# Batch 0's chain from the softmax division to the router input in two token halves

### What is the reference?

```python
x = x + xattn(layernorm(x), ctx)             # softmax over 32 keys, 16 heads of 8
# experts, on n = layernorm(x):
xn = n * rsqrt(mean(n * n) + EPS) * norm_scale
logits = xn @ wg + bg
vals, idx = top_k(logits, 4); gates = softmax(vals)       # gate_full: (token, 16)
h = einsum('th,ehd->etd', xn, w1) + b1
a = minimum(h[..., ::2], 7); b = clip(h[..., 1::2], -7, 7)
s = a * sigmoid(1.702 * a) * (b + 1)
y = einsum('eti,eih->eth', s, w2) + b2
out = x + n + einsum('eth,te->th', y, gate_full)
```

### What does the change do?

Batch 0's division, projection, residual, moments, power, normalisation, transpose and split are each done in two halves of two token blocks, and the halves of the projection and of the transpose have a bank each. On VectorE batch 0's chain runs without the maxima of batch 1 between; these come after the low parts (two ahead of `choose`, two behind it). On GpSimd the spreading of batch 1's maxima comes after the two powers; the casts to w1h of the first eight experts move to ScalarE (`first_split`), ahead of `high_part`. All four spreads of batch 0 but the last are GpSimd's. On TensorE `scores(1)` follows the values of batch 0, and 22 warm-up matmuls in front of `odd_half(0)` become 5. In the steps, `divide`, `residual` and `choose` of batch 1 are cut into pieces laid between later steps, and ON_SCALAR has eight steps where it had seven. The diff, cut to its core:

```diff
-ON_SCALAR = (2, 4, 5, 7, 9, 11, 13)
+ON_SCALAR = (2, 3, 4, 5, 6, 9, 10, 13)
...
-        WO = [bank[4], bank[6]]
-        XNT = [bank[5], bank[1]]
-        LGP = [bank[7], bank[6]]
+        WO = [[bank[4], bank[2]], [bank[6], bank[6]]]
+        XNT = [[bank[5], bank[3]], [bank[1], bank[1]]]
+        LGP = [bank[4], bank[6]]
         GTP = [bank[7], bank[6]]
         GB = [bank[0], bank[7], bank[7]]
         BST = bank[7]
         HB = bank[2:4]
         LAST = bank[2:4]
-        HA = bank[4:6]
+        HA = [bank[5], bank[4]]
...
             def split(e):
                 if e % Q == 0:
                     pool.wait_ge(w1_in[e // Q], 16)
-                nc.gpsimd.tensor_copy(w1_of(w1h, e), w1_of(w1_sb, e)).then_inc(w1h_made, 1)
-                pool.wait_ge(w1h_made, e + 1)
+                if e < 2 * Q:
+                    pool.wait_ge(first_w1h, e + 1)
+                else:
+                    nc.gpsimd.tensor_copy(w1_of(w1h, e), w1_of(w1_sb, e)).then_inc(w1h_made, 1)
+                    pool.wait_ge(w1h_made, e - 2 * Q + 1)
                 nc.gpsimd.tensor_tensor(w1_of(w1l, e), w1_of(w1_sb, e), w1_of(w1h, e).bitcast(FP32),
                                         ALU.subtract).then_inc(w1l_made, 1)
...
-            def power_12(b):
-                pool.wait_ge(v2b_made, b + 1)
-                nc.gpsimd.tensor_tensor(r12[:, b], v2b[:, b], half[:], ALU.pow).then_inc(r12_made, 1)
+            def power_12(i):
+                b, lo, hi = NORM_STEPS[i]
+                pool.wait_ge(v2b_made, i + 1)
+                nc.gpsimd.tensor_tensor(r12[:, b, lo:hi], v2b[:, b, lo:hi], half[:, 0:hi - lo],
+                                        ALU.pow).then_inc(r12_made, 1)
...
             spread_maximum(0)
+            spread_maximum(1)
             spread_maximum(2)
             pool.wait_ge(rows_in, 32)
             add_bias(0)
-            spread_maximum(4)
             add_bias(1)
-            spread_maximum(5)
             pool.wait_ge(pk2_in, 16)
             nc.gpsimd.tensor_copy(wgs[:, 0:E], par("wg")).then_inc(wgh_made, 1)
             pool.wait_ge(wgh_made, 1)
             nc.gpsimd.tensor_scalar(b1p[:], b1_sb[:, E:2 * E], 1.0, None, ALU.add).then_inc(b1p_made, 1)
             nc.gpsimd.tensor_scalar(lmb[:], b1_sb[:, E:2 * E], -1.0, LIMIT, ALU.mult, ALU.add).then_inc(lmb_made, 1)
             split(0)
+            split(1)
             power_12(0)
-            spread_maximum(6)
-            split(1)
-            spread_maximum(7)
-            split(2)
-            split(3)
+            power_12(1)
+            for n in range(G, 2 * G):
+                spread_maximum(n)
+            for e in range(2, Q):
+                split(e)
             power_1(0)
             for e in range(Q, 9):
                 split(e)
-            power_12(1)
-            pool.wait_ge(r12_made, B)
+            power_12(2)
+            pool.wait_ge(r12_made, len(NORM_STEPS))
...
-            def divide(b):
+            def invert(b):
                 dve.wait_ge(den_psum, b + 1)
                 nc.vector.transpose(den[:], DEN[b][:]).then_inc(den_made, 1)
                 dve.wait_ge(den_made, b + 1)
                 nc.vector.reciprocal(rc[:], den[:].rearrange("p (n j d) -> p n j d", j=HG, d=HD)[:, :, :, 0]
                                      ).then_inc(rc_made, 1)
                 dve.wait_ge(rc_made, b + 1)
-                nc.vector.transpose(rs[:].rearrange("p (n t) -> p n t", t=SQ),
-                                    rc[:].unsqueeze(3).to_broadcast([P, NB, HG, HD])).then_inc(rs_made, 1)
-                dve.wait_ge(rs_made, b + 1)
+
+            def divide(i):
+                b, lo, hi = NORM_STEPS[i]
+                cols, blocks = slice(lo * P, hi * P), slice(lo * P // SQ, hi * P // SQ)
+                nc.vector.transpose(rs[:, cols].rearrange("p (n t) -> p n t", t=SQ),
+                                    rc[:, blocks].unsqueeze(3).to_broadcast([P, (hi - lo) * P // SQ, HG, HD])
+                                    ).then_inc(rs_made, 1)
+                dve.wait_ge(rs_made, i + 1)
                 dve.wait_ge(ov_psum, b + 1)
                 dve.wait_ge(q_psum, 2 + b)
-                nc.vector.tensor_tensor(oT[:, b], OV[b][:], rs[:], ALU.mult).then_inc(oT_made, 1)
-
-            def residual(b):
-
-                dve.wait_ge(wo_psum, b + 1)
...
+            def residual(i):
+                b, lo, hi = NORM_STEPS[i]
+                cols = slice(lo * P, hi * P)
+                dve.wait_ge(wo_psum, i + 1)
                 dve.wait_ge(xb_made, b + 1)
-                nc.vector.tensor_tensor(x1[:, b], WO[b][:].rearrange("p (t c) -> p t c", t=T), x_sb[:, b],
-                                        ALU.add).then_inc(x1_made, 1)
-                dve.wait_ge(x1_made, b + 1)
-                for t in range(T):
+                nc.vector.tensor_tensor(x1[:, b, lo:hi], WO[b][i % 2][:, cols].rearrange("p (t c) -> p t c", c=D),
+                                        x_sb[:, b, lo:hi], ALU.add).then_inc(x1_made, 1)
+
+            def moments_2(i):
+                b, lo, hi = NORM_STEPS[i]
+                dve.wait_ge(x1_made, i + 1)
...
+            def variances_2(i):
+                b, lo, hi = NORM_STEPS[i]
+                for t in range(lo, hi):
                     dve.wait_ge(stats2_made, b * T + t + 1)
                     nc.vector.bn_aggr(mv2[:, b, t], stats2[:, b, t]).then_inc(mv2_made, 1)
...
-                nc.vector.tensor_scalar(v2b[:, b], mv2[:, b, :, 1], 1.0 + EPS, EPS * EPS, ALU.mult,
+                dve.wait_ge(mv2_made, b * T + hi)
+
+
+                nc.vector.tensor_scalar(v2b[:, b, lo:hi], mv2[:, b, lo:hi, 1], 1.0 + EPS, EPS * EPS, ALU.mult,
                                         ALU.add).then_inc(v2b_made, 1)
-                nc.vector.tensor_scalar(v2a[:, b], mv2[:, b, :, 1], EPS, None, ALU.add).then_inc(v2a_made, 1)
-
-            def renormalise(b):
...
-            def low_part(b):
-
-                if b == 0:
+            def low_part(i):
+                b, lo, hi = NORM_STEPS[i]
+                cols = slice(lo * P, hi * P)
+                if i == 0:
                     dve.wait_ge(pk2_in, 16)
-                dve.wait_ge(xh_made, b + 1)
-                nc.vector.scalar_tensor_tensor(xlo[:, b], XNT[b][:], par("norm_scale"), xh[:, b].bitcast(FP32),
-                                               ALU.mult, ALU.subtract).then_inc(xlo_made, 1)
+                dve.wait_ge(xh_made, i + 1)
+                nc.vector.scalar_tensor_tensor(xlo[:, b, cols], XNT[b][i % 2][:, cols], par("norm_scale"),
+                                               xh[:, b, cols].bitcast(FP32), ALU.mult, ALU.subtract
+                                               ).then_inc(xlo_made, 1)
...
-            maximum(0)
-            maximum(1)
-            spread_maximum(1)
-            maximum(2)
-            maximum(3)
+            for n in range(G):
+                maximum(n)
             spread_maximum(3)
+            invert(0)
+            divide(0)
+            divide(1)
+            for i in range(2):
+                residual(i)
+                moments_2(i)
+                variances_2(i)
+            renormalise(0)
+            renormalise(1)
+            low_part(0)
+            low_part(1)
             maximum(4)
-            divide(0)
             maximum(5)
-            residual(0)
-            maximum(6)
-            renormalise(0)
-            maximum(7)
-            low_part(0)
             dve.wait_ge(rows_in, 32)
             choose(0)
+            maximum(6)
+            maximum(7)
+            find(0)
             dve.wait_ge(b1p_made, 1)
             upper(0)
             weigh(0)
             upper(1)
             gated(0)
             product(0)
-            divide(1)
             gated(1)
             step(2)
-            residual(1)
-            for n in range(3, 6):
-                step(n)
-            low_part(1)
+            invert(1)
+            step(3)
+            divide(2)
+            step(4)
+            step(5)
+            residual(2)
             step(6)
-            choose(1)
+            moments_2(2)
+            variances_2(2)
             step(7)
             step(8)
+            step(9)
+            low_part(2)
+            step(10)
+            step(11)
+            choose(1)
+            step(12)
+            find(1)
+            step(13)
             weigh(1)
-            for n in range(9, STEPS):
+            for n in range(14, STEPS):
                 step(n)
...
+            def first_split(e):
+                if e % Q == 0:
+                    act.wait_ge(w1_in[e // Q], 16)
+                nc.scalar.copy(w1_of(w1h, e), w1_of(w1_sb, e)).then_inc(first_w1h, 1)
...
-            for n in range(1, 6):
+            for n in range(1, G):
                 exponential(n)
+            for e in range(2 * Q):
+                first_split(e)
             high_part(0)
+            high_part(1)
+            exponential(4)
+            exponential(5)
+            choice(0)
```

(211 more changed lines are left out.)

1 line of the change is left out of this document (removed).

### What did one profiled run look like?

The page is one execution under the profiler, slowest core; times in us unless marked ns, Lnnn a source line. Parts: engine busy times, 40 slices in busy tenths (PEclk is TensorE's granted clock), DMA queues, the critical chain, the costliest instruction groups (busy, mean ns, idle before and its releaser), DMA issues. The chain is left out here.

```text
span 122.9 us, 1520 instructions
## 1 busy us (share of the span) xinstructions
PE 109.6 (89%) x446; PEld 66.4 (54%) x446; DVE 95.1 (77%) x211; ACT 54.4 (44%) x90; POOL 42.2 (34%) x69
## 2 busy tenths in 40 slices
PE   6878798938996899599979999999999999999990
PEld 2353232614844655467745764666766757667640
DVE  0594939767299947978999985788798887887882
ACT  4136651013182762598994596253342242242310
POOL 1245557796999300799990000000120000000000
PEclk9999999996899999999999999999999999999999
DMA  4679930000000199534202067243335441000002
GB/s 95 230 217 342 347 126 0 5 3 0 0 3 0 35 260 270 133 113 135 88 8 85 11 206 207 101 115 129 103 93 176 157 131 40 0 0 0 0 0 85
DMA packets 8552, 12.44 MB, mean 101 GB/s; under 512 B 1073, under 2 KB 3905, under 8 KB 8545
## 3 DMA queue, kind: packets, MB, share of 16 engines
q1 hardware_dynamic: 8256, 12.05, 32.0%
q10 hardware_dynamic: 288, 0.32, 0.8%
HBM read 11.77 MB, written 0.59 MB: 101 GB/s over the span
## 5 line engine op out<-in xcount | busy, mean ns | idle before, releaser
L959 PE MATMUL bank<-xh,w1h 128*128 128x512 f32 x64 | 35.0, 547 | 1.3 <-DVE bt L563 1.3
L733 ACT ACTIVATE ge<-bank,b_sb 128x512 f32<-128x512 f32 x32 | 21.7, 686 | 31.9 <-PE bank L963 31.7
L999 PE MATMUL bank<-sg,w_sb 128*128 128x512 f32 x62 | 31.5, 595 | 0.8 <-DVE sg L590 0.8
L960 PE MATMUL bank<-xh,w1l 128*128 128x512 f32 x64 | 25.5, 399 | 0.0
L963 PE MATMUL bank<-xlo,w1h 128*128 128x512 f32 x64 | 25.5, 398 | 0.0
L590 DVE SCALAR_TENSOR_TENSOR sg<-ge,pg 128x512 f32<-128x512 f32 x31 | 22.4, 721 | 0.6
L563 DVE TENSOR_SCALAR bt<-bank,b1p 128x512 f32<-128x512 f32 x25 | 18.7, 747 | 5.3 <-PE bank L963 5.3
L959 PEld LDWEIGHTS bank<-xh,w1h 128*128 128x128 f32 x64 | 12.2, 191 | 9.9 <-issue 4.4
L960 PEld LDWEIGHTS bank<-xh,w1l 128*128 128x128 f32 x64 | 12.2, 191 | 6.6 <-issue 5.0
L580 DVE SCALAR_TENSOR_TENSOR pg<-bt,gates 128x512 f32<-128x512 f32 x23 | 15.7, 684 | 0.0
L999 PEld LDWEIGHTS bank<-sg,w_sb 128*128 128x128 f32 x62 | 11.5, 189 | 5.4 <-issue 1.7
(11 more groups left out here) (110 smaller groups left out, 124.2 us busy)
## 6 DMA issues: line engine op xcount, KB each, us to landing
gates<-gate_rows SPq DMA_DIRECT2D x29, 256.0 KB, 3.3
w_sb<-in_w SPq DMA_DIRECT2D x4, 512.0 KB, 5.6
w_sb<-in_w SPq DMA_DIRECT2D x4, 256.0 KB, 6.0
x_sb<-in_x SPq DMA_DIRECT2D x2, 256.0 KB, 3.9
out<-o_sb SPq DMA_DIRECT2D x1, 256.0 KB, 3.5
out<-o_sb SPq DMA_DIRECT2D x2, 128.0 KB, 1.8
cx<-in_ctx ACTq DMA_DIRECT2D x1, 160.0 KB, 3.8
pk<-in_first ACTq DMA_DIRECT2D x1, 148.5 KB, 4.4
```

The source lines that it names most:

```text
L733: nc.scalar.activation(ge[n % NS][:], HA[n % 2][:], ACT.Gelu_apprx_sigmoid, bias=b1_sb[:, n % E:n % E + 1]).then_inc(ge_made, 1)
L959: nc.tensor.matmul(dst[:], high, xh[:, b], start=True, stop=False)
L960: nc.tensor.matmul(dst[:], low, xh[:, b], start=False, stop=False)
L999: nc.tensor.matmul(ACC[b][:], w2_sb[:, e], sg[n % NS][:], start=False, stop=last, skip_group_check=True).then_inc(down_done, 1)
```

### What were the times without the change?

| | |
|---|---|
| median of 3 runs | 125.45 us (124.65 to 125.81) |
| profiled execution, its own time | 124.69 us |
| its span in the trace | 122.9 us |
| TensorE (PE) busy | 109.6 us (89%) |
| VectorE (DVE) busy | 95.1 us (77%) |
| ScalarE (ACT) busy | 54.4 us (44%) |
| GpSimd (POOL) busy | 42.2 us (34%) |

### Did it help?

Change in run time: +3.2%.

The changed kernel takes 129.22 us (median of 4, 128.26 to 129.87), where the kernel before takes 125.16 us in the same comparison: a ratio of 1.0316 (95% interval 1.0221 to 1.041), 3.2% slower. Its profiled execution has a span of 126.9 us; before it was 122.9 us.

What follows compares the result with a forecast made beforehand. Bound: how early TensorE's steps run without pause, set by batch 0's chain to the gates and the holes behind it. Gates 3.6 us plus holes 2 us, less 0.6 us for clock: 5 us won, 120.4 us (117.2 to 124.2).

Steps and rivals of the forecast that it cites:

- Gates 3.6 us earlier: Batch 0's chain up to the gates: 5.6 us of savings less about 2 us given back, so gates 3.6 us earlier.
- the sum's other terms: Batch 0's chain: maxima off VectorE 1.4 us, wait for the power 0.5, normalisation 1.2, halves overlapping on three engines 1.5.
- the 1.2 us forecast: Batch 0's normalisation: 1.2 us of its 2.46 us saved, as it runs beside GpSimd's spreads before the change.
- the 2 us: Ahead of batch 0's gates: four late maxima, batch 1's exponentials and ScalarE's table load give about 2 us back.
- The 1 us for earlier denominators: Start of batch 0's chain: denominators 1 us earlier, since batch 1's scores no longer stand ahead of them.
- way to lose: Batch 1's softmax blocks TensorE before the gates, clock halves, ScalarE's upper parts stall steps: 127 us; chance of slower 0.09.
- 2 of 2.9 us of holes in 36 to 54 us: TensorE's holes behind the gates: pieces of work laid between steps win 2 us of the 2.9 us.
- 0.6 us for a lower clock: Stretch with granted clock 0.84 before: fewer warm-up matmuls lower it, costing 0.6 us.
- The change leaves the work from 76 us on as it is: From about 76 us to the end TensorE is never idle, and the change leaves that work alone; no size given.

### Why was the prediction wrong?

The prediction was 120.4 us: 3.6 us from earlier gates of batch 0 and 2 us from filled holes, less 0.6 us for the clock. Measured were 129.22 us, 4 us slower instead of 5 us faster.

**The main cause.** TensorE stops twice in the steps where it didn't before, and behind the second stop its clock falls (0.83 granted in 80 to 90 us). It waits 2.57 us for the weight split of expert 9 and 2.79 us for batch 1's base. Both are orders on another engine. GpSimd's program has expert 9's split behind a power that needs batch 1's variances, and the change, which cuts batch 1's work into pieces laid later, makes these at 56.06 us instead of 49.64. In the kernel before GpSimd waits at that power too, for 8.64 us, but the split behind it is made at 53.15 us, well ahead of its use at 60.55 us. ScalarE's program has batch 1's base behind the copy of batch 1's gates. In the kernel before three steps lay between TensorE's transposes of the gates (67.53 us) and of the base (74.76 us), time enough for ScalarE; the change puts the two back to back. The kernel before, GpSimd's power, TensorE's transposes of the gates and of the base, and ScalarE's base between:

```profile
49.72 1.04 POOL L355 TENSOR_TENSOR r<-v2b,half 128x4 f32<-128x4 f32 x1 [8.64 <-DVE v2b L499]
...
67.53 0.60 PE L926 MATMUL bank<-pk,gate 128*16 128x128 f32 x4 [0.19 <-DVE gate L556]
...
71.50 1.64 ACT L699 ACTIVATE base<-x,nmr,r1p 128x128 f32<-128x128 f32 x4
...
74.76 0.60 PE L902 MATMUL bank<-pk,base 128*128 128x128 f32 x4
```

With both orders turned round and nothing else, the kernel took 121.08 us where the changed kernel took 128.96 us on the same chip: the ratio to the kernel before went from 1.033 to 0.978. So without the two stops the change wins 2.4 us (121.08 beside 123.52) of the 5 forecast. The base alone brought it to 0.988 and the split alone to 0.992; gates made 2.5 us earlier left the wait for the base at 2.79 us. The Trainium skill, in "PSUM — Partial Sum Buffer", section "Engine vs sequencer instructions", says that the queues of ScalarE, VectorE and GpSimd are strictly first in, first out; the trace agrees, with 15.53 us in which GpSimd stood idle ahead of the power and 3.07 us in which ScalarE did ahead of the gates, each with work ready behind.

**How much is waits and how much is clock.** Spans of single executions by the granted clock, in us (the changed kernel's from both times it was run, the others all from one chip):

| kernel | granted clock: span |
|---|---|
| before | 1.000: 121.6 to 121.7; 0.986: 123.2; 0.972: 123.6 |
| changed | 0.960: 126.5, 126.6; 0.958: 126.9; 0.955: 125.6; 0.947: 127.8 to 128.1 |
| changed, ten more early warm-ups | 0.997: 122.6; 0.986: 124.2, 124.9; 0.972: 126.1 |
| changed, both orders turned | 1.000: 118.5; 0.986: 118.9; 0.972: 119.8; 0.971: 119.7 |

The changed kernel itself never ran at nearly full clock; with ten more early warm-ups, and both waits still in it, it did. There it is 0.9 us behind the kernel before (122.6 against 121.7), and with both orders turned the change is 3.2 us ahead (118.5). So the waits cost 4.1 us at nearly full clock, and 5.3 to 6.3 us by the executions at 0.986 and 0.972. The profiled execution of the changed kernel lies another 4.3 us higher (126.9 against 122.6), that of the kernel before 1.2 us (122.9 against 121.7): in these two executions the clock costs some 3 us more than before. These are estimates from single executions, and one of the kernels has ten matmuls more. They show that the waits and the clock both count, and give their shares only roughly.

**Step by step.** The steps of the prediction, and what became of them:

- "Gates 3.6 us earlier": 2.0 us earlier as VectorE makes them (36.29 us against 38.26), and only 0.5 us earlier as TensorE takes them (37.84 against 38.31); in three variants with the same front, whose clock in 26 to 36 us was 0.83 instead of 0.66, TensorE takes them at 36.18 to 36.38 us. The chain from the denominators to the router sum got 3.9 us shorter, of the 4.6 that the sum's other terms make. The normalisation gave the 1.2 us forecast (1.20 us instead of 2.46), and the late maxima and the choice took back the 2 us (7.1 us from router sum to gates, before 5.2). The 1 us for earlier denominators failed: at 18.45 us they come as before, since they wait for the exponentials (the last ends at 17.25 us, before at 17.03) and not for batch 1's scores. What the sum left out, though the way to lose named it, is that batch 1's denominators stand ahead of the gates in TensorE's queue and wait for its last exponential until 35.66 us.
- "2 of 2.9 us of holes in 36 to 54 us": right; 0.15 us of holes is left. At the start of step 6 TensorE stands at 50.29 us, before at 52.44: 2.15 us won, 0.5 of them by the gates. No run tells the pieces between the steps from the other changes here.
- "0.6 us for a lower clock": in the profiled execution the granted clock did fall (0.66 in 26 to 36 us, before 0.83), and the term was too small for it. The 3 us or so by the spans above take in the fall behind the wait for the base, which the term didn't mean. For the early stretch alone, ten warm-up matmuls in its holes brought the gates from 37.84 to 35.91 us, 1.9 us, and the ratio from 1.033 to 1.012, with intervals that overlap. Where the clock fell less with the same front, only 0.3 to 0.5 us of it was left to win.
- "The change leaves the work from 76 us on as it is", so that only the way up to 54 us counts: this step failed, and it decided. The sum had no term for a new stop behind 54 us, and TensorE stops there for 2.57 us at 59.89 us and for 2.79 us at 81.50. The work is the same, but its order against the other engines isn't. I followed batch 0's chain through the new schedule and took batch 1's pieces for harmless, because VectorE has room for them; I didn't ask which calls of GpSimd and ScalarE stand behind what these pieces make.
- The strongest way to lose, at 127 us, named batch 1's softmax ahead of the gates and the clock, which both came true, and ScalarE's upper parts, which didn't: the stop at ScalarE is the base.

### What carries over to other kernels?

When a chain is delayed or cut into pieces, look on every engine at the calls that stand behind its results without needing them: here a weight split behind a power, and a base behind a copy, made waits of 2.57 and 2.79 us, and two moved calls took the kernel from 128.96 to 121.08 us. Two transfers from one engine to another that were steps apart may need that distance, as the gates and the base did here, and an engine with much idle time (ScalarE was 46% busy, GpSimd 32%) can still be late by its order. When warm-up matmuls are taken out of a front with holes, what they did for the clock has to be counted too: with ten put back it was granted 1.00 in 26 to 36 us, without them 0.66 to 0.83.

### What did the runs show of the hardware?

TensorE's clock fell to half, from 2.4 to 1.2 GHz, with no long hole ahead of it. In the changed kernel the longest wait in 20 to 27 us is 1.17 us, with TensorE busy for 3.88 of 6.00 us in 20 to 26 us, and the granted clock was 0.50 in 28 to 34 us. With the holes filled by ten matmuls more it was 1.00 from 20 to 110 us. Nor does the same code always get the same clock: in seven traces with the changed kernel's front it was 0.66 to 0.68 in 26 to 36 us in four, and 0.83 in three, as in the kernel before. The Trainium skill, "TensorE: Matmul & The Clock Gate", section "Part 1: The HAM clock gate (the "warmup" mystery)", says that the clock follows how busy the array has been recently, at half or full rate, and that the point of change differs between runs; the trace agrees with both: matmuls follow every 0.43 or every 0.23 us, and behind the same wait of 2.79 us the clock of 80 to 90 us was 0.83 in the changed kernel and 1.00 with the split moved or the gates made earlier. Behind the wait for the split it went the other way: 1.00 in 54 to 64 us in the changed kernel, 0.83 in a second trace of it. So one execution's clock is no measure of an edit; the spread of several is. The kernel before, too, ran with spans of 121.6 to 123.6 us on one chip, by the clock that it was granted (1.000 to 0.972).
